# The last tile's down product in two halves of its columns, each with its own bank, sum and store

**Trace summary.** The page is one execution under the profiler, slowest core; times in us unless marked ns, Lnnn a source line. Parts: engine busy times, 40 slices in busy tenths (PEclk is TensorE's granted clock), DMA queues, the critical chain, the costliest instruction groups (busy, mean ns, idle before and its releaser), DMA issues.

```text
span 127.9 us, 2124 instructions; the slowest of 8 cores (127.4 to 127.9 us)
## 1 busy us (share of the span) xinstructions
PE 122.9 (96%) x768; PEld 110.5 (86%) x768; DVE 85.1 (67%) x222; ACT 71.2 (56%) x133; POOL 62.4 (49%) x68
## 2 busy tenths in 40 slices
PE   4999999999999999999999999999999999999990
PEld 4999888899887899979989898888899998988990
DVE  0585976157447946999899985987879491574431
ACT  4055987999689453046525347466465824386400
POOL 2220487898797689902024794497237002006410
PEclk9999999999999999999999999999999999999998
DMA  4799992000000000000000000000000000040004
GB/s 138 128 341 241 361 281 33 0 3 0 3 0 0 5 0 0 0 0 5 0 0 0 0 0 3 5 0 0 0 0 5 0 0 0 0 164 5 0 0 164
DMA packets 3033, 6.02 MB, mean 47 GB/s; under 512 B 592, under 2 KB 848, under 8 KB 3024
## 3 DMA queue, kind: packets, MB, share of 16 engines
q1 hardware_dynamic: 3024, 5.90, 15.4%
HBM read 4.85 MB, written 1.05 MB: 46 GB/s over the span
## 4 chain that ended last, share of the span: by engine, by line
PE 93%; DVE 2%; POOL 1%; ACT 1%; issue 1%; POOLq 0%
PE gate_ps L745 26%; PE up_ps L745 23%; PE att_ps L745 22%; PE out_ps L745 9%; PE gate_ps L919 5%; PE att_ps L771 2%; PE turn_ps L900 2%; PE turn_ps L771 2%; PE turn_ps L745 1%; ACT xn L495 1%; PE up_ps L900 1%; DVE bn L605 1%; POOL rstd L415 1%; PE gate_ps L771 1%; DVE resid L714 0%
## 5 line engine op out<-in xcount | busy, mean ns | idle before, releaser
L429 POOL TENSOR_TENSOR hid_lo<-hid,hid_hi 128x512 fp32r<-128x512 f32 x21 | 27.1, 1301 | 23.8 <-ACT hid_hi L521 22.6
L415 POOL TENSOR_TENSOR rstd<-var_eps,minus_half 128x2 f32<-128x2 f32 x12 | 9.3, 776 | 30.9 <-DVE var_eps L611 30.9
L649 DVE TENSOR_TENSOR hid<-gated,up_ps 128x512 f32<-128x512 f32 x24 | 16.4, 685 | 10.9 <-ACT gated L513 8.5
L521 ACT ACTIVATE hid_hi<-hid 128x512 fp32r<-128x512 f32 x24 | 15.0, 630 | 4.9 <-DVE hid L649 4.9
L745 PE MATMUL gate_ps<-xt_hi,gate_up_hi 128*128 128x512 f32 (+1 forms) x56 | 16.1, 369 | 0.0
L745 PE MATMUL gate_ps<-xt_lo,gate_up_hi 128*128 128x512 f32 (+1 forms) x56 | 15.7, 361 | 0.0
L745 PE MATMUL up_ps<-xt_hi,gate_up_hi 128*128 128x512 f32 (+1 forms) x56 | 15.6, 360 | 0.0
L745 PE MATMUL up_ps<-xt_lo,gate_up_hi 128*128 128x512 f32 (+1 forms) x56 | 15.5, 359 | 0.0
L513 ACT ACTIVATE gated<-gate_ps 128x512 f32<-128x512 f32 x18 | 10.6, 592 | 4.0 <-PE gate_ps L745 4.0
L495 ACT ACTIVATE xn<-resid,shift,rstd 128x256 f32<-128x256 f32 x12 | 6.6, 595 | 9.6 <-POOL shift L422 9.5
L605 DVE BATCH_NORM_STATS2 bn<-resid 128x6 f32<-128x256 f32 x24 | 9.0, 417 | 4.2 <-DMA resid<-x 4.0
(11 more groups left out here) (146 smaller groups left out, 337.9 us busy)
## 6 DMA issues: line engine op xcount, KB each, us to landing
gate_up_int<-gate_up SPq DMA_DIRECT2D x6, 256.0 KB, 6.7
resid<-x SPq DMA_DIRECT2D x4, 256.0 KB, 4.9
turned_qk<-down SPq DMA_DIRECT2D x1, 768.0 KB, 9.8
cross<-qkv SPq DMA_DIRECT2D x2, 256.0 KB, 10.2
rope_sb<-rope SPq DMA_DIRECT2D x1, 512.0 KB, 10.1
out<-resid SPq DMA_DIRECT2D x1, 512.0 KB, 2.6
out<-resid SPq DMA_DIRECT2D x1, 384.0 KB, 2.7
prob<-qkv SPq DMA_DIRECT2D x1, 256.0 KB, 10.7
```

The lines of the kernel that those rows point to most:

```text
L415: nc.gpsimd.tensor_tensor(rstd[:, half], var_eps[:, half], minus_half[:], ALU.pow).then_inc(rstd_ready, 1)
L429: nc.gpsimd.tensor_tensor(hid_tile(hid_lo, m), hid[:, m % 3], hid_tile(hid_hi, m).bitcast(F32), ALU.subtract).then_inc(hid_lo_ready, 1)
L521: nc.scalar.activation(hid_tile(hid_hi, m), hid[:, m % 3], ACT.Copy).then_inc(hid_hi_ready, 1)
L649: nc.vector.tensor_tensor(hid[:, m % 3], gated[:, m % 2], up_ps[m % 2][:], ALU.mult).then_inc(hid_ready, 1)
```

**Starting point.**

- Time, median of 3: 129.7 us (129.69 to 130.19)
- Profiled execution: its time, and its span on the slowest core: 129.72 us, 127.9 us
- TensorE products busy / weight loads busy: 122.9 us (96%) / 110.5 us (86%)
- VectorE / ScalarE / GpSimd busy: 85.1 / 71.2 / 62.4 us
- Chain that ended last: TensorE 93%, VectorE 2%
- Mean granted TensorE clock, slowest core: 0.997 of 2.4 GHz

**Reference program.**

```python
def ffn(x, w_gate, w_up, w_down):            # DIM 256, HIDDEN 768, integer weights times 1/127
    gate = jnp.einsum('bsd,hd->bsh', x, wg)
    up = jnp.einsum('bsd,hd->bsh', x, wu)
    h = jax.nn.silu(gate) * up
    return jnp.einsum('bsh,dh->bsd', h, wd)  # the "down" product
x = x + 0.5 * ffn(layernorm(x))
x = x + attention(layernorm(x))
x = x + 0.5 * ffn(layernorm(x))              # the kernel's end is the down product of this line
```

**Change tried.** The last tile's down product no longer fills 256 columns of one bank. It is computed for the left 128 columns into the bank `turn_ps`, all six chunks, and then for the right 128 columns into the bank `gate_ps[0]`, all six chunks, with the same weights loaded for each product. Each half has its own semaphore, its own sum on VectorE and its own store of 64 KB.

```diff
+        last_left_ready, last_left_taken = sem("last_left_ready"), sem("last_left_taken")
...
-            [(0, TILES)] if b < BATCHES - 1 else [(0, 3), (3, 4)])]
+            [(0, TILES)] if b < BATCHES - 1 else [(0, 3)])]
+
+        HALF_COLUMNS = [slice(side * D // 2, (side + 1) * D // 2) for side in range(2)]
+        ALL_STORES = len(STORES) + len(HALF_COLUMNS)
...
+                left, right = HALF_COLUMNS
+                wait(last_left_taken, 1, 1)
+                sp.dma_start(finished[:, TILES - 1:, left], resid[:, BATCHES - 1, TILES - 1:, left]).then_inc(stored, 16)
+                wait(out_taken, OUTS["down", LAST_STREAM, TILES - 1] + 1, len(OUTS))
+                sp.dma_start(finished[:, TILES - 1:, right], resid[:, BATCHES - 1, TILES - 1:, right]).then_inc(stored, 16)
...
                 def fed(stream, t):
                     b, step = stream % BATCHES, ("down", stream, t)
+                    columns, ps = slice(0, D), banks[BANK[step]]
+                    if (stream, t) == (LAST_STREAM, TILES - 1):
+                        left, columns = HALF_COLUMNS
+                        ps = gate_ps[0]
+                        wait(last_left_ready, 1, 1)
+                        nc.vector.scalar_tensor_tensor(resid[:, b, t, left], banks[BANK[step]][:, left], FED_SCALE[stream],
+                                                       resid[:, b, t, left], ALU.mult, ALU.add).then_inc(last_left_taken, 1)
                     wait(out_ready, OUTS[step] + 1, len(OUTS))
-                    nc.vector.scalar_tensor_tensor(resid[:, b, t], banks[BANK[step]][:, 0:D], FED_SCALE[stream],
-                                                   resid[:, b, t], ALU.mult, ALU.add).then_inc(out_taken, 1)
+                    nc.vector.scalar_tensor_tensor(resid[:, b, t, columns], ps[:, columns], FED_SCALE[stream],
+                                                   resid[:, b, t, columns], ALU.mult, ALU.add).then_inc(out_taken, 1)
...
-                def down_part(stream, t, h):
+                def down_part(stream, t, h, columns=slice(0, D), ps=None):
                     hi, lo = (part[stream % 2][:, h, t * P:(t + 1) * P] for part in (hid_hi, hid_lo))
                     wait(*lo_done(stream * CHUNKS + h))
-                    terms = [(hi, down_hi[:, h]), (lo, down_hi[:, h]), (hi, down_lo[:, h])][:ffn_passes]
-                    return products(banks[BANK["down", stream, t]][:, 0:D], terms, h == 0, h == CHUNKS - 1)
+                    terms = [(hi, down_hi[:, h, columns]), (lo, down_hi[:, h, columns]), (hi, down_lo[:, h, columns])][:ffn_passes]
+                    return products((ps or banks[BANK["down", stream, t]])[:, columns], terms, h == 0, h == CHUNKS - 1)
...
+                    if (stream, t) == (LAST_STREAM, TILES - 1):
+
+                        bank_free(step)
+                        wait(hid_ready, CHUNK_STEPS - 1, CHUNK_STEPS)
+                        for columns, ready, ps in zip(HALF_COLUMNS, (last_left_ready, out_ready), (turn_ps, gate_ps[0])):
+                            for h in range(CHUNKS):
+                                last = down_part(stream, t, h, columns, ps)
+                            last.then_inc(ready, 1)
+                        return
```

More of the change, by code:

```diff
@@ L331, in both_runs @@
             wide = eng.value_load(wide_flag[0:1, 0:1], min_val=0, max_val=1)
-            eng.wait_ge(stored, 16 * len(STORES))
+            eng.wait_ge(stored, 16 * ALL_STORES)
             eng.br_lt(wide, 1, on_true=f"{name}_done", on_false=f"{name}_general").branch_hint(at_start)
@@ L385, in _ @@
             wide = sp.value_load(wide_flag[0:1, 0:1], min_val=0, max_val=1)
-            sp.wait_ge(stored, 16 * len(STORES))
+            sp.wait_ge(stored, 16 * ALL_STORES)
             with sp.If(wide > 0):
                 program(1)
-                sp.wait_ge(stored, 2 * 16 * len(STORES))
+                sp.wait_ge(stored, 2 * 16 * ALL_STORES)
         @block.gpsimd
```

**Forecast.** TensorE was taken to bound the kernel's last microseconds. Terms of +1.25 for products, -0.13 for the sum and -0.1 for the store gave about +1.0 us, 130.7 us, 8 times in 10 between 130.2 and 133.4.

**Outcome.** Slower: a run takes 0.64% more time than it did.

The changed kernel takes 130.68 us (median of 10 runs) against 129.93 us for the kernel before in as many runs (its 129.7 us ahead of the change was the median of the first three). The ratio is 1.0064, 95% interval 1.0047 to 1.0081, so the kernel became 0.6 to 1.1 us slower: 0.83 us by the ratio, 0.75 us by the two medians.

What follows compares the result with a forecast made beforehand.

Steps and rivals of the forecast that it cites:

- The path: At the kernel's end: TensorE runs without a gap through the last tile's products, then one sum and one store.
- The pace of a half product: Last tile: each product of 128 columns takes 0.107 to 0.12 us, the pace of weight loads seen in transposes.
- The tile's extra: Last tile: 24 half products take 2.6 to 2.9 us in place of 1.45, 1.1 to 1.4 us more.
- The last sum: VectorE's closing sum: 128 columns take about 0.29 us against 0.42 for 256, 0.13 us less.
- The last store: Closing store: 64 KB in place of 128 KB saves at most 0.22 us; 0.1 us was counted.
- The sum: Whole kernel: +1.25 - 0.13 - 0.1 gives about +1.0 us, 130.7 us.
- The way to an end that is not slower: Last tile: 0.107 us belongs to transposes; half products at 0.066 us give 129.6 us. Chances: same 0.15, faster 0.02.
- the way to a much slower end: Last tile: half products cost 0.227 us like the widest, tile 5.4 us, kernel near 133.4 us; no separate chance given.

**Why the prediction was right.**

The main cause of the outcome: cutting the last tile's twelve products of 256 columns into 24 of 128 doubles its weight loads, and the 128 moving columns are too short (about 0.066 us by columns alone) to cover a load of 128 fp32 weight columns. The loads follow each other every 0.112 us, the tile takes 2.64 us in place of 1.45, and 1.19 us stand on the path that sets the end. With only 64 of the 128 weight columns in each half product and all else the same, the pace fell to 0.06 us, the 24 products took 1.45 us and the kernel 129.85 us, as before the change; with half the moving columns and whole weights the pace stayed at 0.11 us and the kernel took 130.72 us.

The Trainium skill, in "TensorE: Matmul & The Clock Gate", section "LDWEIGHTS (loading the stationary operand)", gives a load's time in ns as its columns divided by 1.2, which makes an estimate of 107 ns for 128 columns and 53 for 64. The trace has 112 and 60 ns from one load's start to the next, close to both; at 64 weight columns the product's own 128 columns may set the spacing, so only the first is a check of the load.

Point by point:

- The path: the prediction held that TensorE runs without a gap into the last tile and that the tile's products, the last sum and the last store set the end. The changed kernel's chain of waits shows the same order, with 2.64 us of products before the sum.
- The pace of a half product: it was put at 0.107 to 0.12 us, from the weight loads of a group of transposes. Measured: 0.112. This was the step that decided the direction, since by columns alone the change would have been nearly free. The transposes could have owed their pace to themselves; the kernels with 64 weight columns and with 64 moving columns show that the pace goes with the weight columns.
- The tile's extra: forecast 1.1 to 1.4 us, measured 1.19 in the chain.
- The last sum: forecast 0.13 us less; it went from 0.42 to 0.29 us.
- The last store: this term missed. The prediction took 0.1 us off, with a bound of 0.22 worked out from the sizes of the stores alone. From issue to the end of the span the change saved 0.23 us in the median of eight cores (0.16 in the slowest). Of that, about 0.16 us goes with the size, as a store of 128 KB behind the same split products shows (2.73 us against 2.57), and about 0.07 with the store's leaving later (2.80 against 2.73).
- The sum: forecast +1.0 us. The measured terms, 1.19 less 0.13 less 0.23, give +0.83, which is what the ratio of the measured times gives (0.6 to 1.1).
- That the forecast time of 130.7 us meets the measured 130.68 so closely is luck: the 129.7 us from which it was counted lies 0.2 us under the kernel before's median of ten runs, and the forecast difference was 0.2 us too large.
- The way to an end that is not slower, a pace that belongs to the transposes and half products at 0.066 us, did not happen, nor did the way to a much slower end, 0.227 us per half product.

What the halves were good for is there too: with the products split but one sum and one store, the kernel took 131.27 us, so the overlapped sum and store give some of the loss back, 0.29 us in the traces from the last tile's first product on. It is a quarter of what the loads cost.

**What to carry to other kernels.**

Before splitting a product along its moving columns, compare the streaming time of the smaller piece with the spacing of weight loads of that type and width in the trace, not with half of the old spacing: in this kernel a split along the moving side loads every weight again. Here 256 columns took 0.120 us per product and the loads can follow each other every 0.112, so the whole product sat right at the edge; with 128 columns and with 64 the pace was that of the loads. No run lets both halves share one load, so what such an order would take is open. Cutting only the closing sum and store, with whole products and so nothing for the first half to run under, brought nothing that the runs resolve (130.14 us against 129.93); with split products it brought 0.29 us, but the split cost about four times that.

**What the runs showed beyond that.**

What a closing store of half the size gains depends on more than its size. Every kernel here issues a store of 384 KB (tiles 0 to 2) shortly before, which needs 2.4 to 2.7 us to land. The last store over all eight cores of each profile, times in us:

| Last store | issued behind the 384 KB store | issued behind the left half's store | landing |
|---|---|---|---|
| 64 KB, weights of 64 columns | 1.12 | 0.72 | 1.8 to 2.1 |
| 128 KB, before the change | 1.25 | | 1.8 to 2.1 |
| 64 KB, products whole, sum and store split | 1.50 | 0.38 | 1.7 to 1.9 |
| 64 KB, 64 moving columns | 2.29 | 1.34 | 1.6 to 1.7 |
| 64 KB, the full change | 2.32 | 1.34 | 1.6 to 1.7 |
| 128 KB, products split, sum and store whole | 2.45 | | 1.8 to 1.9 |

Issued 2.3 us or more behind the large store, which has then all but landed, a store of 64 KB lands about 0.2 us sooner than one of 128 KB. Issued 1.1 to 1.5 us behind it, with the large store still in flight, a store of 64 KB took 1.7 to 2.1 us: nothing was gained with narrow weights, and little where only sum and store were split. The three distances of the 64 KB stores behind the large store put their landings in order; the distance behind the left half's store does not, since 0.38 us gave a shorter landing than 0.72. With 128 KB, leaving 2.45 in place of 1.25 us behind the large store took only 0.07 us off the stretch from issue to end (2.80 to 2.73, medians of eight cores), and halving the store there took off 0.16 more (2.57). No run moved the large store alone, so that it is what holds a close second store back is argued and not shown.
